# Eight slots instead of four for the gathered rows of a graph network's edge stage

### Which function is being tuned?

```python
f0 = x0 @ Wl1_0 * a * inv8                 # node table, 64 scalars
f1 = einsum('num,uv->nvm', x1, Wl1_1) ...  # and 32 vectors of 3
e0, e1 = f0[edge_src], f1[edge_src]        # gather of table rows by edge
h = silu(edge_scalars @ Wfc1)
w0, w1, w2, w3 = split(h @ Wfc2)           # weights of each edge
mid0 = w0 * e0 * sh0
mid1 = w3 * einsum('eum,em->eu', e1, sh1) / sqrt(3)
mid2 = w1[:, :, None] * e0[:, :, None] * sh1[:, None, :]
mid3 = w2[:, :, None] * e1 * sh0[:, :, None]
# segment sums over edge_dst, then linear maps per node
x = layernorm(x + layer(x, ...))
```

### Which lines change?

`e_src` gets eight slots, so the gathers of step T wait for the messages of step T-8. The indices are loaded for four steps at a time, into two buffers that alternate between blocks of four steps; the load for a block waits until the gathers of the block two before it have landed. The loops of GpSimd, ScalarE and VectorE take two blocks (eight steps) in one body, and SyncE's loop as well; TensorE's loop stays as it is. SyncE now issues, for each block of four steps, `es` and `sh` of its two halves and then the indices of the block after the next. At a layer's start both index loads come before `es` and `sh`. Before the second layer GpSimd waits for all messages of the first.

```diff
@@ -27,6 +27,9 @@
 SE = U * P
 NS = -(-E // SE)
 NB = NS // 4
+RING = 8
+
+NPAIR = NB // 2
 WIN = 97
 WX = 64
 WX_SHIFT = 6
@@ -123,10 +126,10 @@
         c_self = sb("c_self", [NP, NT])
         c_conv = sb("c_conv", [NP, NT])
 
-        idx = sb("idx", [P, 2, 2 * U], i32)
+        idx = sb("idx", [P, 2, 4 * U], i32)
         sh = sb("sh", [P, 2, 2 * U, 4])
         es = sb("es", [P, HC])
-        e_src = sb("e_src", [P, 4, U, D])
+        e_src = sb("e_src", [P, RING, U, D])
         e_sh0 = sb("e_sh0", [P, 2, U, D])
         sig = sb("sig", [P, 2, HC])
         hT = sb("hT", [P, 2, HC])
@@ -190,7 +193,7 @@
         s_idx = [sem(f"s_idx{k}") for k in range(2)]
         s_sh = [sem(f"s_sh{k}") for k in range(2)]
         s_es = [sem(f"s_es{k}") for k in range(2)]
-        s_gath = [sem(f"s_gath{k}") for k in range(4)]
+        s_gath = [sem(f"s_gath{k}") for k in range(RING)]
         s_go = sem("s_go")
         s_h = sem("s_h")
         s_sig = sem("s_sig")
@@ -236,6 +239,10 @@
         s_xself = sem("s_xself")
         s_out = sem("s_out")
 
+        def uses(l, b, h):
+
+            return (NPAIR + 1 - h) * l + b + 1
+
         block = ctx.enter_context(nc.Block())
         ftab_v = ftab.rearrange("(i p) f -> p i f", p=NP)
         x_v = x_nodes.rearrange("(i p) f -> p i f", p=NP)
@@ -264,38 +271,52 @@
             sp.dma_start(base_i[0:1, :], more[:, 0, :]).then_inc(s_tab, 16)
             sp.dma_start(more_i[0:1, :], more[:, 1, :]).then_inc(s_tab, 16)
 
-            def load_half(l, b, half, first):
-                B = NB * l + b
+            def load_idx(l, b, h, first):
                 if not first:
 
-                    sp.wait_ge(s_gath[2 * half], 64 * B)
-                    sp.wait_ge(s_gath[2 * half + 1], 64 * B)
-                sp.dma_start(idx[:, half, :], src_t[:, ds((b * 2 + half) * 2 * U, 2 * U)]).then_inc(s_idx[half], 16)
+                    for q in range(4):
+                        sp.wait_ge(s_gath[4 * h + q], 64 * (uses(l, b, h) - 1))
+                sp.dma_start(idx[:, h, :], src_t[:, ds((b * 2 + h) * 4 * U, 4 * U)]).then_inc(s_idx[h], 16)
+
+            def load_sh(l, n, half, first):
+                B = NB * l + n
                 if not first:
 
                     sp.wait_ge(s_tab, 32)
                     sp.wait_ge(s_msg, 4 * B + 2 * half - 2)
                     sp.wait_ge(s_n2, 4 * B + 2 * half - 2)
                 sp.dma_start(sh[:, half, :, :].rearrange("p k c -> p (k c)"),
-                             sh_t[:, ds((b * 2 + half) * 2 * U * 4, 2 * U * 4)]).then_inc(s_sh[half], 16)
-
-            def load_es(l, b, half, first):
-                B = NB * l + b
+                             sh_t[:, ds((n * 2 + half) * 2 * U * 4, 2 * U * 4)]).then_inc(s_sh[half], 16)
+
+            def load_es(l, n, half, first):
+                B = NB * l + n
                 if not first:
 
                     sp.wait_ge(s_h, 4 * B + 2 * half - 2)
-                sp.dma_start(es[64 * half:64 * half + 64, :], es_t[l][ds((b * 2 + half) * 64, 64), :]).then_inc(s_es[half], 16)
+                sp.dma_start(es[64 * half:64 * half + 64, :], es_t[l][ds((n * 2 + half) * 64, 64), :]).then_inc(s_es[half], 16)
 
             def first_loads(l):
+                load_idx(l, 0, 0, l == 0)
+                load_idx(l, 0, 1, l == 0)
                 for half in range(2):
                     load_es(l, 0, half, l == 0)
-                    load_half(l, 0, half, l == 0)
+                    load_sh(l, 0, half, l == 0)
+
+
+            def block_loads(l, n):
+                for half in range(2):
+                    load_es(l, n, half, False)
+                    load_sh(l, n, half, False)
 
             def layer_loads(l):
-                with sp.Fori(1, NB) as b:
-                    for half in range(2):
-                        load_es(l, b, half, False)
-                        load_half(l, b, half, False)
+                load_idx(l, 1, 0, False)
+                with sp.Fori(0, NPAIR - 1) as b:
+                    block_loads(l, 2 * b + 1)
+                    load_idx(l, b + 1, 1, False)
+                    block_loads(l, 2 * b + 2)
+                    load_idx(l, b + 2, 0, False)
+                block_loads(l, NB - 2)
+                block_loads(l, NB - 1)
 
             def table_out(g):
                 t = tiles_of(g)
@@ -340,31 +361,37 @@
                                base=0, pattern=[[-1, P]], channel_multiplier=1).then_inc(s_const, 1)
             pool.memset(acc[:, 0:2, :], 0.0).then_inc(s_acc0, 1)
 
-            def gather_body(l, b, first):
-                B = NB * l + b
+            def gather_block(l, b, h, first):
+                B = NB * l + 2 * b + h
                 for q in range(4):
-                    half = q // 2
+                    slot = 4 * h + q
 
                     pool.wait_ge(s_ftab, 16 * NG * (l + 1))
-                    if q % 2 == 0:
-
-                        pool.wait_ge(s_idx[half], 16 * (B + 1))
+                    if q == 0:
+
+                        pool.wait_ge(s_idx[h], 16 * uses(l, b, h))
                     if not first:
 
-                        pool.wait_ge(s_msg, 4 * B + q - 3)
-                        pool.wait_ge(s_esh, 4 * B + q - 3)
+                        pool.wait_ge(s_msg, 4 * B + q - RING + 1)
+                        pool.wait_ge(s_esh, 4 * B + q - RING + 1)
 
                     pool.sem_inc(s_go, 1)
                     for u in range(U):
-                        k = (q % 2) * U + u
-                        pool.indirect_dma_start(out=e_src[:, q, u, :], out_offset=None, in_=ftab,
-                                                in_offset=bass.IndirectOffsetOnAxis(ap=idx[:, half, k:k + 1], axis=0)
-                                                ).then_inc(s_gath[q], 16)
+                        k = q * U + u
+                        pool.indirect_dma_start(out=e_src[:, slot, u, :], out_offset=None, in_=ftab,
+                                                in_offset=bass.IndirectOffsetOnAxis(ap=idx[:, h, k:k + 1], axis=0)
+                                                ).then_inc(s_gath[slot], 16)
 
             for l in range(2):
-                gather_body(l, 0, l == 0)
-                with pool.Fori(1, NB) as b:
-                    gather_body(l, b, False)
+                if l == 1:
+                    pool.wait_ge(s_msg, NS)
+                    pool.wait_ge(s_esh, NS)
+                gather_block(l, 0, 0, True)
+                gather_block(l, 0, 1, True)
+                with pool.Fori(1, NPAIR) as b:
+                    gather_block(l, b, 0, False)
+                    gather_block(l, b, 1, False)
+                gather_block(l, NPAIR, 0, False)
                 if l == 0:
                     for j, g in enumerate(ORDER):
                         t = tiles_of(g)
@@ -388,21 +415,21 @@
                     act.wait_ge(s_hT, T - 1)
                 act.activation(sig[:, k, :], h_ps, ACT.Sigmoid, scale=FC_SCALE[l]).then_inc(s_sig, 1)
 
-            def edge_body(l, b, last):
-                B = NB * l + b
+            def edge_body(l, b, h, last):
+                B = NB * l + 2 * b + h
                 for q in range(4):
                     T = 4 * B + q
-                    half, k = q // 2, q % 2
+                    half, k, slot = q // 2, q % 2, 4 * h + q
                     if not (last and q == 3):
                         gate(l, T + 1, 1 - k)
-                    act.wait_ge(s_gath[q], 64 * (B + 1))
+                    act.wait_ge(s_gath[slot], 64 * uses(l, b, h))
                     if k == 0:
                         act.wait_ge(s_sh[half], 16 * (B + 1))
                     if not (isinstance(T, int) and T < 2):
 
                         act.wait_ge(s_wfree, T - 1)
                     for u in range(U):
-                        ins = act.activation(e_sh0[:, k, u, :], e_src[:, q, u, :], ACT.Copy,
+                        ins = act.activation(e_sh0[:, k, u, :], e_src[:, slot, u, :], ACT.Copy,
                                              scale=sh[:, half, k * U + u, 0:1])
                     ins.then_inc(s_esh, 1)
 
@@ -490,10 +517,12 @@
                 ins.then_inc(s_f0a, 1)
             for l in range(2):
                 gate(l, NS * l, 0)
-                edge_body(l, 0, False)
-                with act.Fori(1, NB - 1) as b:
-                    edge_body(l, b, False)
-                edge_body(l, NB - 1, True)
+                edge_body(l, 0, 0, False)
+                edge_body(l, 0, 1, False)
+                with act.Fori(1, NPAIR) as b:
+                    edge_body(l, b, 0, False)
+                    edge_body(l, b, 1, False)
+                edge_body(l, NPAIR, 0, True)
 
                 if l == 0:
                     between_layers()
...
@@ -818,12 +849,14 @@
                 hidden(l, T, 0)
                 sh_to_psum(0, NB * l)
                 vec.wait_ge(s_iota, l + 1)
-                vector_rows(T, 0, NB * l)
+                vector_rows(T, 0, NB * l, 0, uses(l, 0, 0))
```

(38 more changed lines are left out.)

### What does the profiler show before the change?

How to read it: one execution, slowest core, us unless ns; L and a number is a source line. 1 busy time by engine, 2 the same in 40 slices (tenths; PEclk the granted TensorE clock), 3 DMA queues, 4 the chain that set the end, 5 groups by cost and what they waited for, 6 DMA issues and landing times.

```text
span 2151.6 us, 56976 instructions
## 1 busy us (share of the span) xinstructions
PE 1915.4 (89%) x17391; PEld 1624.6 (76%) x17392; DVE 1677.2 (78%) x4501; ACT 1488.4 (69%) x5259; POOL 1510.8 (70%) x1593
## 2 busy tenths in 40 slices
PE   8998998998898988988888988988989889899886
PEld 6787777777777777777767877777777777777776
DVE  4788888888888888887637888888888888888875
ACT  2687777777777777776446877777777777777764
POOL 4677777777777777777146777777777777777761
PEclk9999999999999999999959999999999999999999
DMA  6233333333333333333122333333333333333321
GB/s 176 63 75 75 74 75 74 74 75 74 74 75 74 75 74 74 75 74 73 24 56 66 75 75 74 74 75 74 74 75 74 75 74 74 75 74 75 74 66 38
DMA packets 162663, 158.02 MB, mean 73 GB/s; under 512 B 85603, under 2 KB 136216, under 8 KB 162618
## 3 DMA queue, kind: packets, MB, share of 16 engines
q0 software_dynamic: 75264, 128.55, 24.9%
q1 hardware_dynamic: 87130, 28.40, 5.6%
q10 hardware_dynamic: 224, 0.47, 0.1%
HBM read 151.19 MB, written 6.10 MB: 73 GB/s over the span
## 4 chain that ended last, share of the span: by engine, by line
issue 21%; DVE 20%; POOL 20%; PE 18%; DMA 15%; ACT 3%; DVEq 2%; POOLq 1%; ACTq 0%; SPq 0%
POOL e_src L360 20%; DMA e_src<-ftab,idx 14%; PE PS L867 9%; DVE msg L692 3%; PE PS L859 3%; DVE hot L594 3%; DVE t L665 3%; PE PS L910 2%; PE PS L850 2%; DVE p L689 2%; DVE msg L699 2%; DVE hT L649 2%; DVE msg L691 1%; DVE msg L696 1%; ACT e_sh L405 1%
## 5 line engine op out<-in xcount | busy, mean ns | idle before, releaser
L360 POOL DMA_INDIRECT e_src<-ftab,idx x1568 | 1483.1, 946 | 543.0 <-issue 467.9
L867 PEld LDWEIGHTS PS<-hot,msg 128*97 128x97 f32 x12544 | 1135.0, 169 | 302.0 <-issue 168.9
L867 PE MATMUL PS<-hot,msg 128*97 128x97 f32 x12544 | 1194.8, 254 | 158.9 <-ACT msg L412 81.5
L412 ACT ACTIVATE msg<-p,sh 128x64 f32<-128x64 f32 x3136 | 790.7, 335 | 410.2 <-DVE p L689 409.8
L405 ACT ACTIVATE e_sh<-e_src,sh 128x160 f32<-128x160 f32 x1568 | 539.8, 417 | 6.2 <-DMA e_src<-ftab,idx 1.0
L657 DVE TENSOR_TENSOR em<-e_src,PS 128x384 f32<-128x384 f32 x392 | 216.8, 553 | 278.9 <-DMA e_src<-ftab,idx 278.2
L859 PE MATMUL PS<-w_sb,hT 64*128 64x192 f32 x3136 | 370.1, 352 | 35.5 <-DVE hT L649 17.2
L859 PEld LDWEIGHTS PS<-w_sb,hT 64*128 64x128 f32 x3136 | 253.4, 188 | 81.2 <-DVE hT L649 33.3
L850 PE MATMUL PS<-es,w_sb 32*128 32x256 f32 x784 | 277.0, 433 | 2.3 <-issue 1.8
L389 ACT ACTIVATE sig<-PS 128x256 f32<-128x256 f32 x392 | 145.1, 370 | 153.9 <-PE PS L850 153.9
L665 DVE TENSOR_REDUCE t<-em 128x128 f32<-128x384 f32 x392 | 229.6, 586 | 0.0
(11 more groups left out here) (104 smaller groups left out, 412.7 us busy)
## 6 DMA issues: line engine op xcount, KB each, us to landing
e_src<-ftab,idx POOLq DMA_INDIRECT x1568
es<-es_t SPq DMA_DIRECT2D x196, 64.0 KB
ftab<-FT SPq DMA_DIRECT2D x12, 320.0 KB, 3.0
idx<-src_t SPq DMA_DIRECT2D x196, 4.0 KB
sh<-sh_t SPq DMA_DIRECT2D x196, 16.0 KB
XY<-x_nodes SPq DMA_DIRECT2D x1, 2000.0 KB, 14.0
nodes_out<-XY SPq DMA_DIRECT2D x6, 320.0 KB
x_a<-x_ta SPq DMA_DIRECT2D x6, 256.0 KB, 7.2
```

The source lines that it names most:

```text
L360: pool.indirect_dma_start(out=e_src[:, q, u, :], out_offset=None, in_=ftab, in_offset=bass.IndirectOffsetOnAxis(ap=idx[:, half, k:k + 1], ...
L412: ins = act.activation(msg[:, k, u, 1 + m, 0:S0], p1[:, k, u, :], ACT.Copy, scale=sh[:, half, k * U + u, 1 + m:2 + m])
L867: ins = pe.matmul(s_ps(k)[:, c, 0:width], msg[:, k, u, c, :], onehot[:, u, :], start=(u == 0), stop=(u == U - 1))
```

### How fast was the old version?

| | value |
|---|---|
| median of 3 runs | 2154.05 us (2151.8 to 2154.65) |
| profiled execution | 2153.41 us, span 2151.6 us |
| PE / DVE / ACT / POOL busy | 1915.4 (89%) / 1677.2 (78%) / 1488.4 (69%) / 1510.8 (70%) us |
| indirect DMAs on POOL (L360) | 1568, 946 ns each; idle before them 543.0 us, of which "issue" 467.9 us |
| VectorE idle before `em` (L657), which reads the gathered rows | 278.9 us, of which 278.2 released by the gathers' DMA |
| chain that ended last | POOL e_src L360 20%; DMA e_src 14%; PE sums L867 9% |
| DMA engines' share in the edge stage | about 0.3; granted TensorE clock 0.97 over the span |

### Did it help?

Run time went up by 5.7%.

The changed kernel takes 2278.49 us (median of 4 runs, 2273.66 to 2279.7) against 2154.35 us of the kernel before (median of 4): a ratio of 1.0566, 95% interval [1.0537, 1.0596]. It is 5.7% slower, 124 us, where 25 us less were forecast.

What follows compares the result with a forecast made beforehand. GpSimd's issue of gathers was taken to bound the edge stage. Removing 26.1 us of its stops and 0.5 us by earlier index loading gave 2127.5 us; about 1 us lag per layer made it 2129 us, range 2122 to 2146.

Steps and rivals of the forecast that it cites:

- the sum: Whole kernel: 2154 - 26.5 = 2127.5 us from removed GpSimd stops and an earlier index load, then a small lag, expecting 2129 us.
- waits, pace and loads: Edge stage: GpSimd stops of 26.1 us removed, its pace of 5.0 us per four steps unchanged, es about 3 us late.
- GpSimd's stops at the layers' starts: GpSimd's gathers: 12.3 and 13.8 us, mostly waits for messages, the rest for indices; none expected with eight slots.
- 783 issues of 1.25 us: GpSimd's gathers in a layer: issue alone takes 978.8 us, against 991.1 and 992.6 us from first to last gather.
- The late `es` loads: SyncE's es after the index load: TensorE gets it about 3 us late once in four steps, against 2.4 us headroom.
- the lag of 1 us: Consumers behind the gathers: about 1 us lost per layer to late es loads, since whoever falls behind waits less.
- The strongest slower way: Late es loads cost 1 us beyond the headroom in all 96 blocks, giving 2224 us; slower overall had chance 0.08.

### Why was the prediction wrong?

**The main cause of the measured outcome is that VectorE stops in each round of its doubled loop body while code is fetched.** The forecast was 2129 us, in the range 2122 to 2146; the kernel took 2278.5 us. The change doubled VectorE's loop body from 216 and 224 to 428 and 446 instructions. Each round then stopped VectorE, for about 4.4 us at the head of the body in the first layer, and for about 4.5 us there and 2.7 us in the middle in the second, with 2.02 MB in the instruction queue in place of 0.15. In each of the 67 stops at least one packet of that queue starts. The profile doesn't say which engine a packet is for; that they are VectorE's code follows from the runs. With VectorE's body put back to four steps and all else of the change kept, but for how landed gathers are counted, the kernel took 2128.85 us. With the long body alone put into the kernel before, it took 2211.4 us in place of 2152.2. With the body still at eight steps but a third as long, because the branch and its copy for further windows were taken out on VectorE and TensorE, it took 2130.2 us in one run. So neither the ring, nor the order of the loads, nor eight steps in one body cost the time, but the length of the code.

**The step that failed is one that the sum did not have.** The forecast went through waits, pace and loads, and put the cost of the longer loop bodies at nothing without a reason. It measured 149.6 us: 2278.5 us with the long body on VectorE, 2128.85 us with the short one. The kernel before gave two figures that could have raised the question: 18 packets in the instruction queue over 2152 us, so its loops ran without new code, and 0.5 us of "issue" on VectorE once in each loop round. Neither says what a longer body costs. The Trainium skill, page "Runtime: NRT & Kernel Launch", section "Instruction fetch mechanics", has a rule for it: two blocks of 256 instructions are held on most engines, and a taken branch to a block that isn't held waits. By it a body of 428 or 446 instructions is at risk when it lies across three blocks, and one of 216, which never does, is not. The traces agree on the short body (18 packets in the whole kernel). On the long one they agree only if the code's place on the chip isn't the one counted in the built program: counted there, the second layer's loop (1568 to 2014) lies in two blocks, 1536 to 2047, and stopped twice a round; moved by 135 instructions (1703 to 2149) it lies across three and stopped once.

**The stop reached the end because it used up all the headroom.** Eight steps of gathers, at four issues of 1.25 us each, take 8 x 5.0 = 40 us on GpSimd, and eight steps of the consumers, when the rows are there, 8 x 4.40 = 35.2 us. In the first layer one stop of 4.4 us brings them to 39.6; with TensorE's slow stretch behind it a round measures 545.56 - 504.91 = 40.7 us, a little above GpSimd's pace. There the consumers stop catching up: the first clearing of `acc`, which waits for the layer's sums, starts 41 us after the last gather, in place of 15. In the second layer 35.2 + 4.5 + 2.7 = 42.4 us and two slow stretches make a round of 1563.68 - 1519.21 = 44.5 us. The eight slots fill, and GpSimd, which used to set the pace, waits for messages (106.6 us in this layer). The consumers are now the limit.

**TensorE's clock amplified it.** When VectorE stopped for 4.45 us, TensorE had waited 2.65 us for `hT`, and its next eight matmuls took 1.66 us in place of 0.93 at a granted clock of 0.50; after the 2.74 us stop TensorE waited 0.95 and 1.01 us, and a set of 32 sums took 4.47 us in place of 2.99 at 0.65. The granted clock of the changed kernel from 1500 to 1900 us is 0.88, before it was 0.99. The lower level is 1.2 GHz and the higher 2.4 GHz; the Trainium skill, page "TensorE: Matmul & The Clock Gate", section "What's actually happening", has an idle array at the lower one. The trace agrees with it in the 0.50 behind the wait of 2.65 us.

**The second layer lost almost five times as much as the first** (102.5 us from the first clearing of `acc` on, 21.7 us up to it), for the most part because of where its loop lies. With 135 idle instructions ahead of the second loop its rounds had one stop in place of two, and the kernel took 2218.8 us in place of 2278.5 (one run). The loss behind the first clearing of `acc` fell from 102.5 to 39.2 us, and some 12 us of what is left are an estimate of the idle instructions' own price, by how much later the first `hT` of the layer came. The place was chosen by the block of 256 instructions that the Trainium skill names, page "Runtime: NRT & Kernel Launch", section "Instruction fetch mechanics": 1703 and the first loop's 423 leave the same remainder.

**What the forecast had right.** GpSimd's stops at the layers' starts were put at 12.3 and 13.8 us, and eight slots were to remove them. With VectorE's body short, the gathers of a layer took 979.2 and 979.0 us, where 978.8 had been worked out from 783 issues of 1.25 us. So 11.9 and 13.6 us went, and the time was 2128.85 us where 2129 had been forecast. That the two agree within 0.2 us is in part luck, as the kernel before took 2152.2 us beside this run and 2154 in the forecast: the gain was 23.4 us and not 25. The late `es` loads came as described in kind and smaller in size: about 3 us once in four steps was said, and TensorE waited for them 62 times in that kernel, 97.2 us together, so 1.6 us in the mean and 3.2 us at most. The first clearing of `acc` started 17.1 us behind the start of the last gather where it was 16.1 before, which is the lag of 1 us that was forecast for a layer. The strongest slower way, those `es` loads, was not what happened: a kernel without them, the one before with the long VectorE body, was slower too, and a kernel with them was the fastest of all.

**What stays open.** The old kernel with the long body took 67 us less than the changed one, all in the second layer, where its second stop was about 1.3 and not 2.7 us. That loop began two instructions later; whether that or the different ring and loads make the difference was not tried. Why the second layer's loop stopped twice where it lay isn't shown either, as the counted positions don't fit. How much of the loss the lower clock made by itself was not measured apart either.

### What carries over to other kernels?

When a change unrolls a loop, count the instructions of the body on each engine, with all copies that branches make of it, and look at the instruction queue's packets: 18 in the whole kernel meant that the loops ran from what was held, 247 meant fetches in every round. The packets don't tell how long an engine stands still for them: with the second loop moved they were 248, and 60 us were gained. Compare the idle time at the body's head with the headroom of a round; here 4.8 us of headroom in 40 took one stop of 4.4 us almost whole, and failed at two. A longer ring doesn't need a longer body: an inner loop whose counter picks the half of the ring kept the gain and made the kernel 1.1% faster than before (ratio 0.9889, interval 0.9873 to 0.9906).

### What did the runs show of the hardware that was not expected?

- In the changed kernel VectorE's long loop body of 428 to 446 instructions cost stops of 2.6 to 4.8 us, booked as "issue", with 229 more packets and 1.87 MB more in the instruction queue over the kernel; at the head of a body of 216 to 245 instructions the "issue" wait was 0.5 to 1.1 us in nearly every round.
- The place of an unchanged loop in the program was worth 60 us: moved by 135 instructions, it stopped once in eight steps in place of twice, with the same number of packets in the instruction queue (248 and 247).
- Waits of TensorE of only 1 to 2.7 us were followed by stretches at the lower clock: 32 sums took 4.47 us in place of 2.99 after 0.95 us for `hT` and 1.01 us for `acc`. They didn't always bring it: in the kernel before, a wait of 1.01 us at 1543.33 us was followed by 32 sums in 2.98 us.
